# Pair gates by Tanh, second half of the row maxima beside the first exponentials, query and key products in turn, first weights in two loads

**Profiler page.** How to read it: one execution, slowest core, us unless ns; L and a number is a source line. 1 busy time by engine, 2 the same in 40 slices (tenths; PEclk the granted TensorE clock), 3 DMA queues, 4 the chain that set the end, 5 groups by cost and what they waited for, 6 DMA issues and landing times.

```text
span 591.4 us, 7506 instructions; the slowest of 8 cores (583.7 to 591.4 us)
## 1 busy us (share of the span) xinstructions
PE 524.5 (89%) x2900; PEld 291.7 (49%) x2900; DVE 341.0 (58%) x825; ACT 316.3 (53%) x637; POOL 17.8 (3%) x23
## 2 busy tenths in 40 slices
PE   7879988898879999998769899988979999996876
PEld 3444444444446555654434455444535555563642
DVE  3596269834446374755784597447355455545753
ACT  1488786977534303424656678867764413214452
POOL 0080000000000000000000000000000000000000
PEclk9799999999979999999897999999999999998579
DMA  8920002200050000000000000000000000000000
GB/s 227 331 82 1 1 0 65 79 1 1 0 164 0 1 1 1 1 1 0 14 2 1 14 1 2 2 0 0 1 1 0 1 2 0 2 1 0 1 1 27
DMA packets 4067, 15.23 MB, mean 26 GB/s; under 512 B 448, under 2 KB 1600, under 8 KB 3392
## 3 DMA queue, kind: packets, MB, share of 16 engines
q1 hardware_dynamic: 4032, 14.76, 8.3%
HBM read 13.94 MB, written 0.81 MB: 25 GB/s over the span
## 4 chain that ended last, share of the span: by engine, by line
PE 64%; DVE 17%; ACT 14%; DMA 2%; issue 1%; SPq 1%
PE ps L1112 17%; PE ps L1355 11%; PE ps L1402 11%; DVE nm L770 5%; PE ps L1232 3%; PE ps L1165 3%; PE ps L1122 3%; PE ps L1234 3%; DMA img<-patches 2%; ACT regC L565 2%; PE ps L1269 1%; ACT lnv L473 1%; PE ps L1146 1%; ACT rs L477 1%; PE ps L1250 1%
## 5 line engine op out<-in xcount | busy, mean ns | idle before, releaser
L1112 PE MATMUL ps<-z,W 128*128 128x394 f32 (+2 forms) x224 | 86.1, 517 | 3.8 <-DVE z L754 3.0
L1355 PE MATMUL ps<-regA,W1s 128*128 128x396 f16 x384 | 70.5, 330 | 0.0
L770 DVE TENSOR_REDUCE nm<-ps 128x2 f16<-128x394 f32 (+1 forms) x128 | 64.7, 556 | 8.1 <-PE ps L1146 7.9
L1402 PE MATMUL ps<-regC,W2s 128*128 128x396 f16 x384 | 67.0, 330 | 0.0
L1112 PEld LDWEIGHTS ps<-z,W 128*128 128x128 f32 (+1 forms) x224 | 40.3, 192 | 35.8 <-issue 6.5
L1232 PE MATMUL ps<-regA,k 128*69 128x394 f16 (+1 forms) x128 | 44.9, 351 | 9.0 <-DVE nm L770 4.4
L1355 PEld LDWEIGHTS ps<-regA,W1s 128*128 128x128 f16 x384 | 37.0, 98 | 31.9 <-issue 5.7
L1402 PEld LDWEIGHTS ps<-regC,W2s 128*128 128x128 f16 x384 | 37.1, 97 | 28.6 <-issue 1.9
L1112 PE MATMUL ps<-sq,C 128*128 128x394 f32 (+1 forms) x80 | 36.6, 542 | 8.8 <-ACT sq L482 6.5
L1234 PE MATMUL ps<-regA,k 68*69 68x394 f16 (+1 forms) x128 | 44.2, 345 | 0.0
L1146 PE MATMUL ps<-k,regA 128*128 128x197 f16 (+1 forms) x256 | 36.7, 255 | 7.7 <-DVE nm L770 4.9
(11 more groups left out here) (214 smaller groups left out, 875.1 us busy)
## 6 DMA issues: line engine op xcount, KB each, us to landing
img<-patches SPq DMA_DIRECT2D x12, 392.0 KB, 7.0
img<-experts SPq DMA_DIRECT2D x4, 1024.0 KB, 9.4
W<-weights SPq DMA_DIRECT2D x1, 2862.5 KB, 21.1
W<-weights SPq DMA_DIRECT2D x1, 984.0 KB, 10.5
out<-regB SPq DMA_DIRECT2D x4, 198.0 KB, 2.7
W<-weights SPq DMA_DIRECT2D x3, 128.0 KB, 4.9
C<-consts SPq DMA_DIRECT2D x1, 261.0 KB, 8.2
C<-consts SPq DMA_DIRECT2D x1, 214.5 KB, 21.0
```

Of the source, the lines that this page charges most:

```text
L770: V.tensor_reduce(nm[x][0:m, i, cc, 2 * hp:2 * hp + 2], bank(x, b, 2 * T, rows=m).rearrange("p (a t) -> p a t", a=2), AX.X, ALU.max, negat ...
L1112: return mm(bank(x, b, n, rows=rows), lhsT, rhs, start=True, stop=True)
L1355: mm(bank(x, j), W1s[:, ws, o:o + P], xe[x][:, e, zp], start=(e == 0 and ws == 0 and zp == 0), stop=False)
L1402: last = mm(bank(x, (e + 1) % 4), W2s[:, ws, o:o + D], hs[x][:, j, hp], start=(j == 0 and ws == 0 and hp == 0), stop=(j == NJ - 1 and ws = ...
```

**Old kernel.**

- median of 3 runs: 593.21 us (592.64 to 595.07)
- profiled execution, its own time: 593.17 us
- its span, slowest core: 591.4 us (cores 583.7 to 591.4)
- TensorE busy: 524.5 us, 89%
- VectorE busy: 341.0 us, 58%
- ScalarE busy: 316.3 us, 53%
- mean granted TensorE clock: 0.956
- chain that ended last: PE 64%, DVE 17%, ACT 14%, DMA 2%
- DMA in the first three of 40 slices: 227, 331, 82 GB/s

**Task.**

```python
x = patch_embed(images)                       # 196 patches + cls, 128 channels
for l in range(2):                            # two transformer blocks, 8 heads of 16
    q, k, v = split(rmsnorm(x) @ wqkv.T)
    x = x + softmax(q @ k.T / 4) @ v @ wo.T
    x = x + (silu(h2 @ wg.T) * (h2 @ wu.T)) @ wd.T     # h2 = rmsnorm(x)
h = concat(cls_tok, rmsnorm(x))
h = h + memory(layernorm(h))                  # cumulative key/value memory
h = h + experts(layernorm(h))                 # top 1 of 8 experts
u = inp = layernorm(h)                        # the pair stage
for i in range(2):
    t = relu(u @ tW[i] + tb[i]); c = sigmoid(u @ cW[i] + cb[i])
    u = t * c + u * (1.0 - c)
A = relu(s1 + s2 + s3 + ab)                   # pair scores from u
cat = concat(inp, softmax(A) @ u)
z = sigmoid(cat @ ffW + ffb); r = sigmoid(cat @ frW + frb)
h = h + r * inp + z * z
h = h + lora(layernorm(h))                    # 4 gated low-rank experts
```

**Change tried.** The pair gates are made with sigmoid(y) = (1 + tanh(y/2))/2: ScalarE does Relu and Tanh from PSUM with the bias, and VectorE two operations for a mixing; for the closing gates two Tanh, a Square and three vector operations. Tanh's table also has Exp, so an Exp after it keeps that table. The row maxima 12 to 15 alternate with the scores of the first half, in fixed banks (MAXBANK), and the first half's scores need only the first nine maxima. Query and key products come as q0, k0, q1, k1. The first block's qkv weights are a load of their own, and its other weights (656 KB of 984 KB) come after the second stream's images. ORDER is a new table for the tensor, scalar and vector engines (left out here).

```diff
...
-BLOCK0 = [("qkv0", 5 * D), ("wo0", 2 * D), ("gate0", DFF), ("up0", DFF), ("down0", 3 * D)]
+QKV0 = [("qkv0", 5 * D)]
+BLOCK0 = [("wo0", 2 * D), ("gate0", DFF), ("up0", DFF), ("down0", 3 * D)]
...
+MAXBANK = [1, 3, 1, 2, 0, 1, 2, 0, 1, 2, 3, 2, 3, 2, 3, 2]
...
-    LNEXP = "natural_log_exp_and_others"
+    SETS = {"lnexp": "natural_log_exp_and_others", "tanh": "exp_and_others"}
...
-            part(W, weights, WFIRST, WBLOCK0, block0_loaded)
+            part(W, weights, WFIRST, WQKV0, qkv0_loaded)
             for q in range(PIECES):
                 load(0, 1, q)
+            part(W, weights, WQKV0, WBLOCK0, block0_loaded)
...
+                if name == "exp":
+                    name = "tanh" if loaded_set[0] == "tanh" else "lnexp"
                 if loaded_set[0] != name:
                     loaded_set[0] = name
-                    if name == "lnexp":
-                        A.preload_act_table_set(LNEXP)
+                    if name in SETS:
+                        A.preload_act_table_set(SETS[name])
...
-                    def sigmoids(n, parts):
-
-                        functions("lnexp")
-                        wait(clamped, n)
-                        for y in parts:
-                            last = A.activation(y, y, ACT.Exp, scale=-1.0)
-                        last.then_inc(sigmoid_act.of[x], 1)
...
-                        for k, (dst, g, b) in enumerate(((qh, 0, 1), (qh, 1, 2), (kt, 0, 3), (kt, 1, 0))):
-                            yield
-                            wait(qk_mm, 4 * l + k)
-                            A.copy(dst[x][:, g].rearrange("p i t -> p (i t)"), bank(x, b, IT)).then_inc(qk_ready.of[x], 1)
-                        yield
-
-                        wait(qk_ready, 4 * l + 3)
+                        def head_copies(g):
+                            for k, (dst, b) in enumerate(((qh, 1 + g), (kt, 3 - 3 * g))):
+                                yield
+                                wait(qk_mm, 4 * l + 2 * g + k)
+                                A.copy(dst[x][:, g].rearrange("p i t -> p (i t)"), bank(x, b, IT)).then_inc(qk_ready.of[x], 1)
+
+                        yield from head_copies(0)
+                        yield
+
+                        wait(qk_ready, 4 * l)
                         for a in range(2, GH):
                             last = A.activation(qmh[x][:, a], qh[x][:, 0], ACT.Copy, scale=c("hmask", a, a + 1))
                         last.then_inc(qm1_ready.of[x], 1)
-                        yield
-                        A.copy(*(t[x][0:HR].rearrange("p g i t -> p (g i t)") for t in (k2, kt))).then_inc(k2_ready.of[x], 1)
-                        yield
+                        yield from head_copies(1)
...
+                        wait(qk_ready, 4 * l + 3)
+                        A.copy(*(t[x][0:HR].rearrange("p g i t -> p (g i t)") for t in (k2, kt))).then_inc(k2_ready.of[x], 1)
...
+                            for k in (range(7) if g == 0 else range(7, 16)):
+                                s, cc = k // 2, k % 2
+                                m = TC[cc][1]
+                                yield
+                                functions("exp")
+                                wait(score_mm, 16 * l + k)
+                                A.activation(pt[x][s // 2 % 2][0:m, cc, 2 * (s % 2):2 * (s % 2) + 2].rearrange("p a t -> p (a t)"),
+                                             bank(x, cc, 2 * T, rows=m), ACT.Exp).then_inc(exp_ready.of[x], 1)
...
-                        A.activation(tS[x], bank(x, 2 - 2 * i), ACT.Relu, bias=w("tb", i, i + 1))
-                        yield
-                        yield from sigmoids(i, [cS[x]])
+                        A.activation(tS[x], bank(x, 2 - 2 * i), ACT.Relu, bias=w("tb", i, i + 1)).then_inc(sigmoid_act.of[x], 1)
+                        yield
+                        functions("tanh")
+                        A.activation(cS[x], bank(x, 3 - 2 * i), ACT.Tanh, scale=0.5, bias=w("cb", i, i + 1)).then_inc(sigmoid_act.of[x], 1)
...
-                    yield from sigmoids(2, [tS[x], cS[x]])
+                    functions("tanh")
+                    wait(pair_mm, "gates")
+                    A.activation(cS[x], bank(x, 0), ACT.Tanh, scale=0.5, bias=w("frb")).then_inc(sigmoid_act.of[x], 1)
+                    A.activation(tS[x], bank(x, 2), ACT.Tanh, scale=0.5, bias=w("ffb")).then_inc(sigmoid_act.of[x], 1)
+                    yield
+                    wait(sigmoid_act, "force")
+                    A.activation(tS[x], tS[x], ACT.Square, scale=0.5, bias=0.5).then_inc(sigmoid_act.of[x], 1)
...
+            for name, n in (("cb", 2), ("frb", 2)):
+                V.tensor_scalar(w(name, 0, n), w(name, 0, n), 0.5, None, ALU.mult)
...
+            def prepare_qkv0():
+
+                dve.wait_ge(qkv0_loaded, 16)
+                V.tensor_scalar(w("qkv0", 0, 2 * D), w("qkv0", 0, 2 * D), w("ln1_0"), DH ** -0.5, ALU.mult, ALU.mult)
+                V.tensor_scalar(w("qkv0", 2 * D), w("qkv0", 2 * D), w("ln1_0"), None, ALU.mult).then_inc(block0_ready, 1)
...
                         for n in range(NMAX):
                             yield
-                            maximum(l, n, (n + 1) % 3)
-                            if n == ROWS0 + 3:
-                                yield
-                                masked_low(l, 0)
-                        yield
-                        masked_low(l, 1)
+                            if n == 2:
+                                query_low(1)
+                                yield
+                            if n == 3:
+                                keys(1)
+                                yield
+                            maximum(l, n, MAXBANK[n])
+                            if n in (9, 10):
+                                yield
+                                masked_low(l, 0, n - 9)
+                        for hp in range(2):
+                            yield
+                            masked_low(l, 1, hp)
...
-                    def clamp(parts):
-
-                        for y, src, bias in parts:
-                            last = V.tensor_scalar(y, src, bias, -87.0, ALU.add, ALU.max)
-                        last.then_inc(clamped.of[x], 1)
-
                     yield
                     scale_z(9, zf)
                     for i in range(2):
                         yield
 
                         src = zf if i == 0 else xh[x][:, 0].rearrange("p i t -> p (i t)")
-                        wait(pair_mm, f"mix{i}")
-                        clamp([(cS[x], bank(x, 3 - 2 * i), w("cb", i, i + 1))])
-                        yield
-                        wait(sigmoid_act, f"exp{i}")
-                        V.tensor_tensor(dS[x], src, tS[x], ALU.subtract).then_inc(own.of[x], 1)
-                        yield
-
-                        wait(sigmoid_act, f"inv{i}")
-
-                        wait(own, seen[0])
-                        seen[0] += 1
-                        V.scalar_tensor_tensor(cS[x], cS[x], 1.0, rs[x][:, 0], ALU.add, ALU.mult)
-                        then(V.tensor_tensor(dS[x], dS[x], rs[x][:, 0], ALU.mult))
-                        then(V.scalar_tensor_tensor(dS[x], cS[x], 2.0, dS[x], ALU.subtract, ALU.mult))
-                        V.tensor_tensor(xh[x][:, i].rearrange("p i t -> p (i t)"), dS[x], src, ALU.add).then_inc(pair_dve.of[x], 1)
...
+                        wait(sigmoid_act, f"relu{i}")
+                        then(V.tensor_tensor(dS[x], src, tS[x], ALU.subtract))
+                        yield
+                        wait(sigmoid_act, f"mix{i}")
+                        then(V.scalar_tensor_tensor(dS[x], cS[x], 1.0, dS[x], ALU.add, ALU.mult))
+                        V.scalar_tensor_tensor(xh[x][:, i].rearrange("p i t -> p (i t)"), dS[x], -0.5, src,
+                                               ALU.mult, ALU.add).then_inc(pair_dve.of[x], 1)
...
-                    wait(pair_mm, "gates")
-                    clamp([(tS[x], bank(x, 2), w("ffb")), (cS[x], bank(x, 0), w("frb"))])
-                    yield
-                    wait(sigmoid_act, "inv2")
-
-                    for k, y in enumerate((tS[x], cS[x])):
-                        V.scalar_tensor_tensor(y, y, 1.0, rs[x][:, k], ALU.add, ALU.mult)
-                    then(V.tensor_tensor(dS[x], rs[x][:, 1], zf, ALU.mult))
-                    V.scalar_tensor_tensor(tS[x], tS[x], 2.0, rs[x][:, 0], ALU.subtract, ALU.mult)
-                    then(V.scalar_tensor_tensor(dS[x], cS[x], 2.0, dS[x], ALU.subtract, ALU.mult))
-                    V.tensor_tensor(tS[x], tS[x], tS[x], ALU.mult)
-                    then(V.tensor_tensor(Xf, Xf, dS[x], ALU.subtract))
+                    wait(sigmoid_act, "frame")
+                    then(V.scalar_tensor_tensor(dS[x], cS[x], 1.0, zf, ALU.add, ALU.mult))
+                    then(V.scalar_tensor_tensor(Xf, dS[x], 0.5, Xf, ALU.mult, ALU.add))
+                    yield
+                    wait(sigmoid_act, "square")
```

(194 more changed lines are left out.)

**Effect.** Run time went down by 4.2%.

The changed kernel takes 568.4 us where the kernel before takes 593.2: the ratio is 0.9581, with a 95% interval of 0.954 to 0.9623, so 24.8 us less. The forecast was 580.5 us (571 to 591): the direction was right, and the gain was twice the forecast one.

The account below looks back on a forecast made before the run. The matrix engine was taken to bound the kernel, with time to win at both ends and where it idles. Terms 3.7 + 3 + 1 + 2 + 3 = 12.7 us off 593.2 gave 580.5 us, range 571 to 591.

Parts of the forecast that it names:

- The two mixing gates of the last stream: Last stream's two mixings at the kernel's end: 5.0 us from shorter gates, less one 1.28 us table load, 3.7 us.
- The closing gates: Kernel's end: gates fall from 9.0 to about 2.7 us; 3 of 6.3 us counted, as the other stream's products fill in.
- The clock of the last stretch: Kernel's end: the clock is 0.67 there, and less waiting may lift it, worth 1 us.
- The split load: Kernel's start: two thirds of the first block's weights follow the second image set, which then arrives sooner, worth 2 us.
- Attention order: Four attention stages: first exponentials beside the second half of the maxima, keys 0 two products earlier; 3 us, unproven by rows.
- The way to slower, reloads of tables: Alternating streams reload Tanh and Ln tables, ten on the path, plus 6 us of blocked turns: 602 us; slower, chance 0.09.

**Why the prediction had the direction right and half the size.**

The measured time is 568.4 us against 593.2 before (ratio 0.9581, 0.954 to 0.9623). The main cause is the shorter pair gates together with a table of turns that is set to them, where the table of turns says how many steps of one stream an engine issues before it goes to the other. The kernel before with only the Tanh gates took 588.5 us in its old turns. With only a table searched anew for it, it took 591.4 us, and with the Tanh gates and a table searched for them 575.5 us: 17.7 of the 24.8 us come with this pair, where each by itself gives 4.7 and 1.8. On one core the two stretches that hold the pair stage, from the end of the experts to the store, fell from 119.8 to 101.2 us with that pair, and to 97.8 us in the changed kernel.

The prediction, term by term:

- *The two mixing gates of the last stream, 3.7 us.* The mechanism was right: from product to product the gate with the table load lasts 3.8 us and the second, without one, 2.5, where the old ones took 4.7 each. Together that is 3.1 us less. The Tanh took 0.59 us and not the 0.53 assumed.
- *The closing gates, 3 us of 6.3 saved.* The last stream's closing gates took 9.1 us before and 2.6 after, 6.6 less. The forecast had put the new ones at 2.7; its own prices for three activations and three vector operations in a row give 3.3, and the trace has some of them side by side. The sum kept less than half of the saving, on the ground that the other stream's products fill the gap.
- *The clock of the last stretch, 1 us.* It was said rightly that less waiting would lift the clock, but this term was mis-sized. From the end of the experts to the last store the clock went from 0.79 to 0.96. What goes with such a rise is read from cores that run the same instructions: in the kernel before, five cores at 0.79 took 57.9 to 58.1 us for that stretch and two at 0.88 took 55.7; in the kernel with Tanh gates and searched turns, two at 0.90 took 49.2 and one at 1.00 took 44.9. By these pairs an estimated 4 to 7 us go with the rise to 0.96, not to be parted from the gates that made it. Mixings, closing gates and clock had 7.7 us in the sum; the stretch gave 12.4.
- *What was left out.* This is the step that failed most. The sum priced the gates only where they end the kernel, in the last stretch, on the ground that the other stream fills the gaps elsewhere. The first round's pair stage shares its engines with the other stream's attention, and that stretch fell from 61.9 to 52.3 us, 9.6 us that had no term. With the Tanh gates and searched turns alone it fell by 7.2. The prediction also never asked what the new turns were worth: with the order on each engine fixed, a chain that ends sooner gains only if the order lets the next step use it.
- *The split load, 2 us.* The second image set arrived at 14.70 us and not at 16.67, 2.0 us sooner, as forecast (the load behind it is 664 KB and not 656). With the split undone the kernel took 571.4 us, 3.0 more, and the median core was 3.4 us later at the end of the first round's experts. Yet the changed kernel reaches that place at 271.1 us, no sooner than the kernel before: what the split gave, the rest of the change took back there. Why is open; the kernel before in searched turns reaches it at 267.0.
- *Attention order, 3 us over four stages.* Order and split together are 7.1 us from the Tanh kernel in searched turns (575.5) to the changed kernel (568.4), or 11.7 when the changed kernel too gets searched turns (563.8). Less the split's 3.0 that is 4 to 9 us, more than the 3 forecast. It shows from the first round's store to the end of the second round's experts, 197.2 us against 191.9 with Tanh gates. The changed kernel with the old gates and searched turns, 597.5 us in all, has 193.9 there against 197.1 for the kernel before in searched turns, so the order is worth 3 to 5 us in that stretch, with the old and with the new gates.
- *The way to slower, reloads of tables.* The reloads came, 33 loads instead of 25, which is 10.3 us of ScalarE at 1.283 us each. They did not decide, as ScalarE still had less to do than before (311.1 us against 316.3). The one in the last stream's first mixing gate did stand in the chain.

TensorE's busy time for the same 2900 instructions fell by 13.8 us over the kernel. That figure is no separate gain of 13.8 us. When 35 products that nobody reads raised the clock of the old tail from 0.80 to 0.89, the kernel took 594.3 us, no less than before: on the slowest cores the tail had gained 2.4 us by the products of the closing gates, and the last idle products took it back.

On the reloads the Trainium skill, "ScalarE: Activation LUTs", section "What ACT_TABLE_LOAD costs", gives 1283 ns for the load and about 1380 ns of drain for every switch. The trace agrees with the load (1283 ns) and not with the drain: the load began 0.02 us after the Relu and the Tanh 0.01 us after the load, so a gate costs 1.3 us more and not 2.7. By the page's figure eight more loads would be an estimated 21 us, and the gate in the chain would have been slower than the old one.

On the clock, the rows show two levels. In the kernel before, four products ahead of a mixing gate took 1.52 us (2.4 GHz) and the four behind it 3.02 (1.2 GHz), with TensorE idle for 2.0 of the 4.7 us between; in the changed kernel 1.45 and 2.89 us, with TensorE idle for the last 3.2 us ahead of them. The Trainium skill, "TensorE: Matmul & The Clock Gate", Part 1, says that the gate follows how busy the engine has been; the trace agrees.

**What to carry to other kernels.**

In a kernel whose engines run two streams in a fixed order, shortening a chain and setting the order to it are one change: here they gave 4.7 and 1.8 us apart and 17.7 together, so a part is fairly judged only in turns made for it. Price a shortened chain in every round in which its stage occurs, also where another stream seems to fill the gaps, since the stage that overlapped with attention gave nearly as much (9.6 us) as the bare tail (12.4). To compare two stages use the same two marks in both traces. A difference of busy times mixes less work with a higher clock, and a row of equal times can hold different work: 540 to 570 us said that the clock had risen from 0.67 to 1.00, the marks say from 0.79 to 0.96. Look at all cores too, since cores that run the same instructions at another clock show what the clock is worth.

**What the runs showed of the hardware beyond what was expected.**

A Tanh of 128x396 from PSUM with bias took 586 ns, as a Relu with bias did (590 ns), and the old Exp without bias from SBUF 528 ns. A switch of ScalarE's table cost 1283 ns with no gap behind it. The cores of one execution of the kernel before, with the same instructions, ran the last stretch at a granted clock of 0.79 in 57.9 to 58.1 us or at 0.88 in 55.7. A clock bought with 35 idle products, 0.89 instead of 0.80 over 60 us, left the kernel at a ratio of 1.0019 (0.9995 to 1.0042): two cores reached 0.94 and took 54.9 and 55.0 us, and the six others took 58.1 to 58.4.
